# A graph layer with a mixture of experts: three written-out sweeps of tiles instead of two, and edge groups at every step of a tile

**Trace summary.** The page is one execution under the profiler, slowest core; times in us unless marked ns, Lnnn a source line. Parts: engine busy times, 40 slices in busy tenths (PEclk is TensorE's granted clock), DMA queues, the critical chain, the costliest instruction groups (busy, mean ns, idle before and its releaser), DMA issues.

```text
span 1099.6 us, 14823 instructions
## 1 busy us (share of the span) xinstructions
PE 769.6 (70%) x4965; PEld 741.2 (67%) x4965; DVE 438.7 (40%) x1310; ACT 306.7 (28%) x566; POOL 612.5 (56%) x575
## 2 busy tenths in 40 slices
PE   1125574793477335788787794898989779979993
PEld 0115473793366335688687793798979679979993
DVE  6302221340034111243356460354576664547562
ACT  5001010000000011113043350234355435647561
POOL 4575676637622676476764767453703463545443
PEclk9999999999999996678688795796998889989997
DMA  7955795483338464546537783535644875657433
GB/s 209 291 174 141 194 266 140 135 211 105 100 94 196 114 156 138 166 153 213 179 100 230 227 247 101 149 95 186 207 153 141 212 158 128 164 100 206 96 77 39
DMA packets 115742, 175.67 MB, mean 160 GB/s; under 512 B 16024, under 2 KB 91989, under 8 KB 115544
## 3 DMA queue, kind: packets, MB, share of 16 engines
q0 software_dynamic: 35104, 69.22, 25.5%
q1 hardware_dynamic: 56564, 67.20, 21.9%
q10 hardware_dynamic: 24004, 38.39, 11.1%
HBM read 117.41 MB, written 57.29 MB: 159 GB/s over the span
## 4 chain that ended last, share of the span: by engine, by line
PE 48%; another core or an unknown queue 15%; issue 13%; DVE 8%; DMA 6%; POOL 5%; ACT 3%; DVEq 1%; SPq 0%; ACTq 0%; POOLq 0%
PE ps_agg L836 19%; PE ps_h L964 13%; PE ps_o L979 11%; DVE w_lo L1192 2%; POOL G L592 2%; POOL y_d L604 2%; POOL result L614 1%; DMA result<-osw,add_i 1%; ACT hf L760 1%; PE ps_g L902 1%; DMA G<-xn_d,src_t 1%; PE ps_y L950 1%; PE ps_m L893 1%; DMA xe_int<-in_src 1%
## 5 line engine op out<-in xcount | busy, mean ns | idle before, releaser
L592 POOL DMA_INDIRECT G<-xn_d,src_t x416 | 417.1, 1003 | 237.0 <-issue 117.1
L836 PE MATMUL ps_agg<-S,G 128*128 128x48 f32 x1664 | 291.3, 344 | 131.9 <-issue 68.8
L836 PEld LDWEIGHTS ps_agg<-S,G 128*128 128x128 f32 x1664 | 288.2, 267 | 137.5 <-issue 109.0
L760 ACT ACTIVATE hf<-ps_h,b_t 128x256 f32<-128x256 f32 x240 | 100.5, 470 | 334.1 <-PE ps_h L964 182.0
L964 PE MATMUL ps_h<-y_hi,w_hi 128*128 128x256 f32 x480 | 149.4, 311 | 29.7 <-ACT hf L760 12.8
L1160 DVE TENSOR_TENSOR S<-iota_w,rel_t 128x192 f32<-128x192 f32 x104 | 36.8, 360 | 332.3 <-PE ps_agg L836 165.8
L964 PE MATMUL ps_h<-y_lo,w_hi 128*128 128x256 f32 x480 | 143.9, 300 | 8.5 <-issue 8.5
L964 PE MATMUL ps_h<-y_hi,w_lo 128*128 128x256 f32 x480 | 144.7, 301 | 3.0 <-issue 2.9
L1375 DVE TENSOR_TENSOR h_lo<-hf,h_hi 128x512 fp32r<-128x512 f32 x120 | 82.6, 691 | 158.0 <-ACT h_hi L763 137.5
L604 POOL DMA_INDIRECT y_d<-yr,pos_i x50 | 68.9, 1379 | 112.2 <-issue 63.6
L964 PEld LDWEIGHTS ps_h<-y_hi,w_hi 128*128 128x128 f32 x480 | 101.5, 211 | 32.7 <-issue 15.8
(11 more groups left out here) (168 smaller groups left out, 651.8 us busy)
## 6 DMA issues: line engine op xcount, KB each, us to landing
w_raw<-in_L_ffn_W ACTq DMA_DIRECT2D x36, 1024.0 KB
y_d<-fill SPq DMA_DIRECT2D x46, 647.5 KB
yg<-y_d SPq DMA_DIRECT2D x32, 259.0 KB
G<-xn_d,src_t POOLq DMA_INDIRECT x416
w_raw<-in_L_ffn_W SPq DMA_DIRECT2D x4, 1024.0 KB
r_d<-osw SPq DMA_DIRECT2D x15, 256.0 KB
G<-r_d SPq DMA_DIRECT2D x15, 256.0 KB, 4.7
x_sb<-in_x SPq DMA_DIRECT2D x5, 560.0 KB
```

What stands on the lines that cost most here:

```text
L592: pool.indirect_dma_start(G[:, k, :], None, xn_d, bass.IndirectOffsetOnAxis(src_t[:, n, c:c + 1], 0)).then_inc(main.gathered[n % NR], 16)
L760: nc.scalar.activation(hf[:, j % 2, m, :], ps_h[:, j % 2, m * T:(m + 1) * T], ACT.Gelu, bias=b1_t[:, e * KH + c:e * KH + c + 1]).then_inc( ...
L836: return nc.tensor.matmul(ps_agg[:, k // GT % 2, m * WIN:(m + 1) * WIN], G[:, k, m * 128:(m + 1) * 128], S[:, k, :], start=start, stop=stop)
```

**Starting point.**

| what | value |
|---|---|
| median of 3 runs | 1107.25 us (1101.04 to 1107.53) |
| the profiled execution's own time | 1101.42 us |
| its span | 1099.6 us |
| PE (matmul) busy | 769.6 us, 70% |
| GpSimd busy | 612.5 us, 56% |
| VectorE busy | 438.7 us, 40% |
| ScalarE busy | 306.7 us, 28% |
| moved by DMA | 175.67 MB, 160 GB/s over the span |

**Computes.**

```python
def gnn(x, src, dst, edge_weight, weight, bias):
    msgs = (x @ weight)[src] * edge_weight[:, None]
    return segment_sum(msgs, dst, 3125) + bias

def ffn(xf, Wg, bg, W1, b1, W2, b2):
    top_w, top_i = top_k(xf @ Wg + bg, 2)
    top_w = softmax(top_w)
    w_dense = sum(one_hot(top_i, 8) * top_w[..., None], axis=1)
    out = 0
    for e in range(8):
        h = gelu(xf @ W1[e] + b1[e], approximate=False)
        out = out + w_dense[:, e:e + 1] * (h @ W2[e] + b2[e])
    return out

x = x + gnn(layernorm(x), src, dst, edge_weight, gnn_weight, gnn_bias)
x = x + ffn(layernorm(x), Wg, bg, W1, b1, W2, b2)
```

**Change tried.** The nodes are cut into four sets instead of three, and the first three have a written-out sweep. The first set has 6 blocks instead of 10. A visit's edge groups are spread over all eight steps of its tile, where they stood at steps 3 to 7. The results that lie aside are those of 23 tiles instead of 15, in three loads instead of two, and are added in threes. The runtime loop's order of experts, the filling of the rows' places and the splitting of the first weights are moved to fit.

```diff
-PAD_ROWS = 512
+PAD_ROWS = 768
 
-CHUNK_BLOCKS = ((4, 4, 2), (4, 3), (4, 2, 2))
+CHUNK_BLOCKS = ((3, 3), (4, 2), (4, 3), (4, 2))
...
-    PAIRS_AT = (3, 3, 4, 3, 2, 2, 2, 2, 2, 2, 1, 2, 1, 0, 0, 0)
+    PAIRS_AT = (3, 2, 3, 2, 2, 2, 2, 2, 2, 2, 2, 1, 1, 2, 1, 2, 1, 2, 1, 2, 1, 0, 0, 0)
...
-    LINEAR_AT = {v: CHUNKS[L0 + n] for n, v in enumerate((3, 4, 8, 11, 13))}
+    LINEAR_AT = {v: CHUNKS[L0 + n] for n, v in enumerate((3, 5, 9, 13, 19, 21))}
...
-    SEND_AT = [COMPLETE[0] + pairs_beside(CHUNKS[0]) + 2] + [U0 - 1] * (L0 - 2) + [U0 + 1]
-    SEND_AT += [min(HEAD_U[v] + PAIRS_AT[v] // 2 + (3 if c in [s.last for s in SETS] else 4), NP) for v, c in RANK_AT.items()]
+    SEND_AT = [COMPLETE[0] + pairs_beside(CHUNKS[0]) + 2, U0 + 1]
+    SEND_AT += [min(HEAD_U[v] + PAIRS_AT[v] // 2 + (2 if c in [s.last for s in SETS] else 4), NP) for v, c in RANK_AT.items()]
...
-    FILL_AT = ([2 + e for e in range(X)], [11 + e for e in range(X)])
+    FILL_AT = ([1 + e for e in range(X)], [9 + e // 2 for e in range(X)])
...
-    OLD = ([(7, 8), (6, 9), (5, 10), (4, 11)], [(0,), (1, 14), (2, 13), (3, 12)])
-    OLD_AT = {1 + n: tiles for n, tiles in enumerate(OLD[1])}
+    OLD = ([(0, 15, 16), (1, 14, 17), (2, 13, 18), (3, 12, 19)], [(4, 11, 20)], [(5, 10, 21), (6, 9, 22), (7, 8)])
+    OLD_AT = {1: (1, OLD[1][0]), 2: (2, OLD[2][0]), 4: (2, OLD[2][1]), 5: (2, OLD[2][2])}
...
-    SPLIT_AT = {1 + n: (n // (2 * STEPS), 1 + n // STEPS % 2, n % STEPS) for n in range(4 * STEPS)}
+    SPLIT_AT = {}
+    for n in range(4 * STEPS):
+        SPLIT_AT.setdefault(1 + n // 2, []).append((n // (2 * STEPS), 1 + n // STEPS % 2, n % STEPS))
...
-            at = [[a + k for k in range(n) if NQ - 1 + k * (NQ + 1) // n == step] if n else [] for step in range(2 * NQ)]
+            at = [[a + k for k in range(n) if k * 2 * NQ // n == step] if n else [] for step in range(2 * NQ)]
...
-                if v < X:
-                    fill_rows(sp, SETS[2], v)
+                if v < 2 * X:
+                    fill_rows(sp, SETS[2 + v // X], v % X)
...
             load_old(1)
+            sp.wait_ge(s_old_added, 16 * TH * (len(OLD_ORDER) - OLD_PLACES + 2))
+            load_old(2)
...
                 if i in OLD_AT:
-                    add_old(1, OLD_AT[i])
+                    add_old(*OLD_AT[i])
```

More of the change, by code:

```diff
@@ L106, in gnn_moe_layer @@
     STEPS = KD * H // SC
-    assert PAD_ROWS == 2 * T and KD * H == KH * D
+    assert KD * H == KH * D
     GT, WIN, NR = 4, 48, 8
@@ L138, in gnn_moe_layer @@
     NTR = NT - AHEAD
-    assert CHUNKS[-1].z == NB
+    assert CHUNKS[-1].z == NB and PAD_ROWS == STILL * T
     MORE = 369
@@ L159, in gnn_moe_layer, with old_place @@
         assert HEAD_U[v] >= COMPLETE[c.index]
-    SEND_AT = [COMPLETE[0] + pairs_beside(CHUNKS[0]) + 2] + [U0 - 1] * (L0 - 2) + [U0 + 1]
-    SEND_AT += [min(HEAD_U[v] + PAIRS_AT[v] // 2 + (3 if c in [s.last for s in SETS] else 4), NP) for v, c in RANK_AT.items()]
+    SEND_AT = [COMPLETE[0] + pairs_beside(CHUNKS[0]) + 2, U0 + 1]
+    SEND_AT += [min(HEAD_U[v] + PAIRS_AT[v] // 2 + (2 if c in [s.last for s in SETS] else 4), NP) for v, c in RANK_AT.items()]
     assert sorted(SEND_AT) == SEND_AT and SEND_AT[-1] == NP
-    FILL_AT = ([2 + e for e in range(X)], [11 + e for e in range(X)])
-    OLD = ([(7, 8), (6, 9), (5, 10), (4, 11)], [(0,), (1, 14), (2, 13), (3, 12)])
-    OLD_AT = {1 + n: tiles for n, tiles in enumerate(OLD[1])}
-    OLD_SPANS = [[(4, 8), (8, 12)], [(0, 4), (12, AHEAD)]]
+    FILL_AT = ([1 + e for e in range(X)], [9 + e // 2 for e in range(X)])
+    OLD = ([(0, 15, 16), (1, 14, 17), (2, 13, 18), (3, 12, 19)], [(4, 11, 20)], [(5, 10, 21), (6, 9, 22), (7, 8)])
+    OLD_AT = {1: (1, OLD[1][0]), 2: (2, OLD[2][0]), 4: (2, OLD[2][1]), 5: (2, OLD[2][2])}
+    OLD_ORDER = [v for group in OLD for tiles in group for v in tiles]
+    OLD_PLACES = NR * GT // TH
+    assert sorted(OLD_ORDER) == list(range(AHEAD))
+    def old_place(v):
+        n = OLD_ORDER.index(v)
+        return n if n < OLD_PLACES - 1 else n - (OLD_PLACES - 1)
     SWEEP = [range(X) if k % 2 == 0 else range(X - 1, -1, -1) for k in range(len(SETS))]
@@ L183, in is_new @@
         return 2 <= v < len(VISITS) and LOADS[v] not in LOADS[:v]
-    SPLIT_AT = {1 + n: (n // (2 * STEPS), 1 + n // STEPS % 2, n % STEPS) for n in range(4 * STEPS)}
-    assert max(SPLIT_AT) < COMPLETE[0] and len(SPLIT_AT) == X
+    SPLIT_AT = {}
+    for n in range(4 * STEPS):
+        SPLIT_AT.setdefault(1 + n // 2, []).append((n // (2 * STEPS), 1 + n // STEPS % 2, n % STEPS))
+    assert max(SPLIT_AT) < COMPLETE[0]
     WIDE = D + 3
@@ L428, in _ @@
             sp.wait_ge(s_const, 1)
-            sp.dma_start(out[N + T:N + 2 * T, :].rearrange("(h p) d -> p h d", p=128), fill[:, :, 0:D]).then_inc(s_pads, 16)
+            for k in range(1, STILL):
+                sp.dma_start(out[N + k * T:N + (k + 1) * T, :].rearrange("(h p) d -> p h d", p=128),
+                             fill[:, :, 0:D]).then_inc(s_pads, 16)
             sp.wait_ge(s_xn_rows, 32 * NC)
@@ L447, in _ @@
                 if c.index < L0 - 1:
-                    for e in range(4 * c.index, 4 * c.index + 4):
+                    for e in range(X):
                         fill_paced(SETS[1], e)
@@ L478, in load_old @@
             def load_old(n):
-                for v in sorted(v for tiles in OLD[n] for v in tiles):
-                    sp.dma_start(G[:, v * TH:(v + 1) * TH, :],
+                for v in [v for tiles in OLD[n] for v in tiles]:
+                    a = old_place(v) * TH
+                    sp.dma_start(G[:, a:a + TH, :],
                                  r_d[v * T:(v + 1) * T, :].rearrange("(h p) d -> p h d", p=128)).then_inc(s_old[n], 16)
@@ L607, in add_old @@
             def add_old(n, tiles):
-                pool.wait_ge(s_old[n], 16 * len([v for tiles in OLD[n] for v in tiles]))
+                pool.wait_ge(s_old[n], 16 * sum(map(len, OLD[n])))
                 pool.wait_ge(s_old_i[n], 1)
@@ L614, in add_old @@
                         pool.indirect_dma_start(out, bass.IndirectOffsetOnAxis(old_i[:, v, h:h + 1], 0),
-                                                G[:, v * TH + h, :], None, compute_op=ALU.add).then_inc(s_old_added, 16)
+                                                G[:, old_place(v) * TH + h, :], None, compute_op=ALU.add).then_inc(s_old_added, 16)
                 olds.append(tiles)
@@ L632, in _ @@
                                                 fill[:, h, 0:D], None).then_inc(q.added[h], 16)
-                    pool.wait_ge(s_pads, 16)
+                    pool.wait_ge(s_pads, 16 * (STILL - 1))
                     for s in SETS[:STILL]:
@@ L744, in _ @@
                 act.wait_ge(main.used, RING + 2 * u * GT)
-                split_high(*SPLIT_AT[u])
+                for step in SPLIT_AT[u]:
+                    split_high(*step)
             for c in SETS[0].chunks:
@@ L1197, in pairs @@
                     group(u, 1)
-                    if u in SPLIT_AT:
-                        split_low(*SPLIT_AT[u])
+                    for step in SPLIT_AT.get(u, ()):
+                        split_low(*step)
             def bias(c):
@@ L1293, in sweep_tables @@
                     cx, step = 1 - cx, step * 2
-                own(V.tensor_scalar(end_f[:, :], scx[cx][:, SHX:SHX + X], 1.0, None, ALU.add))
-                own(V.tensor_tensor(first_f[:, :], end_f[:, :], tl[:, :], ALU.subtract))
+                upto = scx[cx][:, SHX:SHX + X]
+                own(V.tensor_scalar(first_f[:, :], upto, -1.0, upto[:, X - 1:X], ALU.mult, ALU.add))
+                own(V.tensor_scalar(first_f[:, :], first_f[:, :], 1.0, None, ALU.add))
+                own(V.tensor_tensor(end_f[:, :], first_f[:, :], tl[:, :], ALU.add))
                 own(V.tensor_copy(first_i[:, :], first_f[0:1, :]))
@@ L1302, in sweep_tables @@
                 own(V.tensor_reduce(past[:, :], ge1[:, :, :].rearrange("p e g -> p g e"), AX.X, ALU.add))
-                own(V.tensor_scalar(past[:, :], past[:, :], -1.0, 0.0, ALU.add, ALU.max))
+                own(V.tensor_scalar(past[:, :], past[:, :], -1.0, float(X), ALU.mult, ALU.add))
+                own(V.tensor_scalar(past[:, :], past[:, :], float(X - 1), None, ALU.min))
                 own(V.tensor_copy(expert_i[:, :], past[0:1, :]))
@@ L1309, in sweep_tables @@
                 own(V.tensor_tensor(trow[:, :], trow[:, :], iota_w[:, 0:NTR], ALU.add))
-                own(V.tensor_scalar(past[:, :], iota_w[:, 0:NTR], end_f[:, X - 1:X], float(X * ROOM), ALU.is_ge, ALU.mult))
+                own(V.tensor_scalar(past[:, :], iota_w[:, 0:NTR], end_f[:, 0:1], float(X * ROOM), ALU.is_ge, ALU.mult))
                 own(V.tensor_tensor(trow[:, :], trow[:, :], past[:, :], ALU.max))
@@ L1408, in old_nodes @@
             def old_nodes(n):
[L1410 to L1413, removed]
+                for k in range(STILL):
+                    at = [v for tiles in OLD[n] for v in tiles if v // X == k]
+                    if at:
```

(6 more changed lines are left out.)

**Predicted.** Gathers were taken to pace the sums before the first tile, then tiles run beside the remaining sums, then tiles alone: 1107 - 120 + 186 - 30 - 51 = 1092 us, between 1045 and 1135 us.

**Effect.** The kernel now needs 3.3% more time.

The changed kernel takes 1146.5 us (median of 10 runs, 1131.84 to 1153.61), the kernel before 1107.39 us (10 runs): a ratio of 1.0326, with a 95% interval from 1.0268 to 1.0384. It is slower by 3.3%, and lies above the range of the prediction. Runs of more than 1.5% over the fastest of the same kernel count as slow; the medians here are of all runs, this ratio is of the others. The profiled execution took 1147.89 us.

What follows compares the result with a forecast made beforehand.

Steps and rivals of the forecast that it cites:

- the tail at -51 us: Stretch in which only tiles run: 14 loop tiles become some nine, -61 us, less 10 us given back, so -51 us.
- crowd fewer tiles: In the tail: delayed adds, 2.07 us each, fall on fewer tiles; with new weights for every tile, 10 us given back.
- the rival: In the loop: new weights for nearly every tile make it slow; the prediction's 10 us covered these and the adds; no chance given.
- the head: Stretch before the first tile, edge sums paced by gathers: nine pairs fewer, 136 us, 16 us kept, so -120 us.
- chunk work: Work on chunks that remains ahead of the first tile, for which 16 us of the 136 us saving was held back.
- the middle: Stretch where written-out tiles run beside remaining edge sums: 21 visits and 38 pairs take 628 us, +186 us before spreading.
- the -30 us: Beside the edge groups: groups at all eight steps instead of five fill PE waits and let gathers move earlier, estimated -30 us.
- ScalarE's wait of 147.9 us: In the old kernel's middle: ScalarE's GELU stood 147.9 us, read as late weights and included in 9.9 us a pair.
- the prediction's way to a slower kernel: Strongest opposite case: spreading gains nothing and extra sweep boundaries stall, 1130 us; slower by over 1% had chance 0.32.
- two extra sweep boundaries: In the slower case: two more ends of sweeps stall on the last chunk's rows; with no spreading gain, 1130 us.

**Why the prediction was wrong.**

**The main cause is the delayed adds.** The results of the written-out tiles lie aside, and GpSimd adds them into the output after the last edge group. With a third sweep these are 23 tiles instead of 15, and the loop that should hide them has ten tiles instead of 14. Left out altogether, the changed kernel took 1088.9 us instead of 1146.5 us; that is 1.1% faster than the kernel before with all its adds (ratio 0.9888), and not 3.3% slower. The traces place this behind the edge groups, whatever the stage ahead of it took: the part there lasted 261.4 us with all adds, 230.1 us without the eleven tiles' adds in the loop, and 202.1 us without any. In the old kernel the same part lasted 259.2 us, and 251.5 us without the adds in its loop (ratio 0.9936 of the whole time). The old kernel's other adds, ahead of its loop, were not taken away, so how much it pays for all of its own stays open.

**The step that failed: the tail at -51 us.** The prediction let 14 loop tiles become some nine, at 12 us each (-61 us), and gave back 10 us for new weights and for adds that "crowd fewer tiles". There were ten, and the part behind the edge groups, now 13 tiles instead of 17, took 261.4 us instead of 259.2 us: +2 us instead of -51 us. That is a miss of 53 us. What was mis-sized is the crowding: the adds alone made 59 us of that part (261.4 us with them, 202.1 us without). Without them it is 57 us shorter than the old kernel's, near the -61 us, but by luck: four tiles went and not five, and a tile of the old loop took 14.1 us and not 12 (197.8 us for 14). An add was priced by its time on GpSimd and as if it stood off the path; the 2.07 us taken for it is, besides, the mean of the loop's own adds, while a delayed add of the old kernel took 1.56 us in the median, so the price of one add was not the fault. In fact up to six adds and their landing stand in one queue ahead of the loop's own two; VectorE waits for the landing of those (47.5 us in the loop, 16.8 us before); the split of the next weights stands behind that wait in VectorE's order; and TensorE waits for the split (39.8 us, 9.8 us before). One such tile lasted 32.2 us for 12.2 us of matmuls. No run kept the adds and left out the waits for their landing, so how the loss divides between the two is open.

The Trainium skill (DMA: Bandwidth & Descriptors, section SWDGE vs HWDGE vs iDMA) says that a DMA that accumulates can be issued from GpSimd alone. In the traces here every accumulating DMA does stand on GpSimd; no run tried another engine.

**New weights for every tile were the rival, and are not enough by themselves.** With no new weights brought in during the loop, the time fell by 19 us; with the weights coming in and the adds left out, the loop ran at 14.2 us a tile, end included, and TensorE's waits for the split fell to 4.2 us. So most of these waits came from VectorE, which splits the weights, being late itself.

**Right, and 20 us short: the head.** Nine pairs of edge groups fewer ahead of the first tile were priced at 136 us, of which 16 us were held back for chunk work: -120 us. They brought -139.8 us (400.1 to 260.3 us), so what was held back did not show.

**Nearly right: the middle.** The visits with edge groups were forecast at +186 us for eight more visits (tiles of one expert) and nine more pairs, less 30 us for groups spread over all eight steps, +156 us in all, and came to +184.1 us. With the groups put back at five steps the kernel took 1174.1 us instead of 1146.5 us, so the spreading is a gain; but that run's trace, of its shortest execution, has 625.6 us for these visits, and 624.4 us with the groups spread. So the -30 us cannot be found in the stage where it was forecast, and the +186 us without it is what both traces show. Three traces of the same code have 612 to 628 us for this stage, so a gain of some 10 us could not be told from that.

Two readings beneath it are not borne out. ScalarE's wait of 147.9 us in the old kernel was taken as weights that come in late. The profile names nothing that ended it, and during the longest, 38.1 us, ScalarE had its splits of weights behind it at 655.3 us, while TensorE's matmuls of that tile came one by one, with idle time before them that waited for nothing the profile shows:

```profile
685.36 0.37 PE L964 MATMUL ps_h<-y_lo,w_hi 128*128 128x256 f32 x1 [2.43 <-issue]
693.33 0.84 ACT L760 ACTIVATE hf<-ps_h,b_t 128x256 f32<-128x256 f32 x2 [38.08 <-remote]
```

And the prediction's way to a slower kernel, 1130 us, was that spreading gains nothing and that "two extra sweep boundaries" stall on rows of the last chunk that are ready late. There is one extra boundary: the old kernel has such a boundary beside its edge groups too, and its visit 7 (counted from 0, the last of a sweep) lasted 45.2 us. In the changed kernel visits 7 and 15 lasted 57.6 and 60.2 us. With the last chunk of each set taken one visit earlier they lasted 25.2 and 40.2 us, and the kernel 1129.0 us, 17.5 us less. So that fear was real too, but it is the smaller part, beside 57.6 us for the adds.

The head's gain is thus paid back at once: -139.8 us there and +184.1 us for eight more visits beside the edge groups is +44 us. That this is close to the +36 us forecast is luck in part, since the head came out 20 us better and the middle 28 us worse. It had to be earned by a shorter tail, and the adds took that away.

**What to carry to other kernels.**

When work is moved ahead of a loop and its results are to be merged later, count the merges per tile of what is left to hide them: here 22 adds beside ten tiles cost 32.5 us in the loop, where 14 adds beside 14 tiles cost 8.1 us. A queue that is worked off in order turns such work into a wait for whoever comes behind it, so follow it to the third engine (add, output buffer, weight split, matmul) before it is called hidden. And before a saving at the head is counted, see whether it has to be paid again in the middle, and which stage has to earn it.

**What the hardware showed that was not expected.**

There are stretches in which TensorE's matmuls, with no wait in front of them that the profile shows, come at multiples of about 0.7 us, while GpSimd issues one gather after another to refill its ring. TensorE's timeline in the changed kernel, after a send before which GpSimd had stood 23.89 us:

```profile
530.61 0.37 PE L993 MATMUL ps_o<-w_hi,h_lo 128*128 128x256 f32 x1 [2.43 <-issue]
531.31 0.24 PE L850 MATMUL ps_agg<-S,G 128*128 128x48 f32 x1 [0.33 <-issue]
533.41 0.24 PE L850 MATMUL ps_agg<-S,G 128*128 128x48 f32 x1 [1.86 <-issue]
...
540.41 0.24 PE L850 MATMUL ps_agg<-S,G 128*128 128x48 f32 x1 [2.56 <-issue]
```

The windows give 31 matmuls in the 32 us from 517 us on, at a granted clock of 0.50 (the 1.2 GHz level) and 90 GB/s of DMA. Sixteen such sums take 1.72 us at the full clock and 3.62 us at the lower one elsewhere in the same trace, so the clock alone does not explain it. These 32 us are more than half of visit 7 (57.6 us), and with the chunks one visit earlier that visit, 25.2 us long, is without them. The old kernel has such a stretch too, from 658 us on, and nearly all of the wait of 38.1 us that the prediction took for late weights lies in it. What makes them was not tried, and stays open; so does how much of the difference between the two kernels' middles is theirs.
